# Field-pair products on TensorE: from eight 64x32 tiles to two 64x128 tiles in three of four chunks, with the sums visited two at a time

## The chip, the cores and the metric

The kernel runs on one core of a Trainium2 chip. The metric is the device time of one execution in microseconds. The core's engines are TensorE (PE in the rows; PEld is its weight load), VectorE (DVE), ScalarE (ACT), GpSimd (POOL), and SyncE (SP), which only issues transfers. They run their own instruction lists and meet at semaphores.

## What is computed

A recommendation tower over 2048 samples, all in fp32. 32 fields are looked up in 32 tables of 64 columns. For each of the 496 pairs of fields (p, q) with its own 64x64 matrix the kernel needs one number for each sample, and three dense layers follow:

```python
e = jnp.stack([tbl_0[ids[:, 0]], ...], axis=1)               # 2048 x 32 x 64
p, q = e[:, rows, :], e[:, cols, :]                           # all pairs, 496
pij = jnp.einsum('bpe,dpe,bpd->bp', p, kernel, q)             # kernel 64 x 496 x 64
z = pij @ W.T + b                                             # W 256 x 496
h = jnp.concatenate([z, dense_ctx], axis=1)                   # 256 + 16
h = jnp.maximum(h @ W_top1 + b_top1, 0.0)                     # 512
h = jnp.maximum(h @ W_top2 + b_top2, 0.0)                     # 256
y = h @ W_top3                                                # 1
```

## The kernel before

**Chunks.** The samples go in four chunks of 512. Two fields make a "double": an array of 128 partitions (2 fields x 64) by 512 samples, `emb_t`. There are 16 doubles. The work of chunk i is 92 slots, 32 batches, 46 sums and one join; the layers of chunk i run inside chunk i+1, those of the last chunk at the end.

**A slot** (`slot`, L775) takes a pair of doubles (m, j). TensorE multiplies the two fields of double m by their matrices against the two fields of j: two products with 64 rows contracted and 128 outputs, one from partitions 0 to 63 into one PSUM bank, one from partitions 64 to 127 into the next. It is written as eight matmuls on tiles of 64 rows by 32 columns. VectorE then multiplies both banks by double j (`multiply`, L656) into `prod`, a ring of 12 blocks, two for a slot. Four slots of a chunk have `j` None: pairs within a double, where the eight tiles read different doubles; VectorE does these in four quarter operations (L653).

**A batch** (`batch`, L789) does the same for one 128-sample tile of double m against four doubles at once, with the samples as stationary operand and the matrices moving. VectorE multiplies (L667), and ScalarE adds up over 64 columns (`reduce`, L586).

**A sum** (`sum_quad`, L818) takes a quad, the four blocks of two slots, and adds each over its 64 rows with eight matmuls on 64x32 tiles against a selection vector, into `sums` in PSUM. `join` (L801) adds the batches' sums there on 128x32 tiles, and ScalarE copies `sums` out. The layers (L861), the turns (transposes of gathered doubles, L747) use the full 128x128 array.

**What sets the order.** `program()` writes one list of steps, and each engine walks it. After each unit (slot or batch) at position `at` it appends the sums that are due: a quad is due SUM_LAG = 4 units after its last slot. PSUM results of slots, batches and turns share a ring of RING = 3 pairs of banks: a unit waits on TensorE until the unit three before it has been read (`ring_free`). The ring of `prod` holds three quads: VectorE's slot of quad q waits until quad q-3 has been summed:

```python
wait(dve, s_summed, quad - PROD_QUADS + 1)
dve.wait_ge(s_bilinear, g + 1)
```

**Gathers.** GpSimd issues indirect DMAs (L501), 8 for a double, for chunk 0 at the start and for chunks 1, 2 and 3 while the chunk before runs (paced against `s_bilinear`). So gathers run in chunks 0, 1 and 2 and none in chunk 3.

Of the kernel before, what the change touches and what calls it, by code (L numbers as in the profile page):

```python
# [8 lines left out]
EMB = 64  # L9
# [6 lines left out]
P = 128  # L16
# [6 lines left out]
NCHUNKS = len(CHUNKS)  # L23
# [48 lines left out]
NQUADS = NBLOCKS // 4  # L72
assert NBLOCKS % 4 == 0 and 2 * NBLOCKS + BATCHED == 496
GROUP_QUADS = 32
HALVES = 2
QUARTER = 32
NGROUPS = -(-NQUADS // GROUP_QUADS)

RING = 3
SUM_LAG = 4  # L80
PROD_BLOCKS = 12
PROD_QUADS = PROD_BLOCKS // 4
BATCH_PRODS = 3
TURNED_BEFORE = 2
REDUCE_LAG = 2
# [26 lines left out]

BATCHED_AT = NQUADS - (NGROUPS - 1) * GROUP_QUADS
BATCHED_ROWS = BATCHED // (HALVES * 4)
# [61 lines left out]
def sum_rows():  # L176
    rows = [0] * (NSUMS * P)
    for n in range(NBLOCKS):
        quad = n // 4
        for half, pair in enumerate(block_pairs(n)):  # L180
            rows[(quad // GROUP_QUADS * HALVES + half) * P + n % 4 * 32 + quad % GROUP_QUADS] = pair_index(*pair)
    for m in BATCHED_ROWS_OF:
# [38 lines left out]
def program():  # L221

    steps = [("turn", 0, (j, 1)) for j in range(LOOKED_UP)] + [("fold", 0, 0)]
    turned = LOOKED_UP
    sums, reduces = [], []
    for at, (kind, i, which) in enumerate(ALL_UNITS):
        if i == 0:
            needed = max(row_of(unit) for unit in ALL_UNITS[at:at + TURNED_BEFORE] if unit[1] == 0)
            steps += [("turn", 0, (j, 1)) for j in range(turned, needed + 1)]
            turned = max(turned, needed + 1)  # L230
        steps.append((kind, i, which))
        if kind == "slot":
            quads = [q for q in range(NQUADS) if last_slot_of_quad(q) == which]
            sums += [(at + SUM_LAG, ("sum", i, q)) for q in quads]
            if which == NSLOTS - 1:
                sums.append((at + SUM_LAG + 1, ("join", i, 0)))
            if i > 0 and which in SQUARES:
                steps.append(("squares", i, SQUARES[which]))
            if i + 1 < NCHUNKS and which in SQUARES_EARLY:
                steps.append(("squares", i + 1, SQUARES_EARLY[which]))  # L240
            if i + 1 < NCHUNKS and which in TURNS_EARLY:
                steps.append(("turn", i + 1, (TURNS_EARLY[which], 2)))
            if i > 0 and which in LAYERS:
                first = 2 * LAYERS.index(which)
                steps += [("layer", i - 1, k) for k in range(first, min(first + 2, NOUTS))]
        else:
            reduces += [(at + REDUCE_LAG * (half + 1), ("reduce", i, (*which, half))) for half in range(HALVES)]
        while sums and sums[0][0] <= at:
            step = sums.pop(0)[1]
            if step[0] == "join":  # L250
                steps += [r for _, r in reduces if r[1] == step[1]]
                reduces = [r for r in reduces if r[1][1] != step[1]]
            steps.append(step)
        copy_near = any(due <= at + REDUCE_HOLD and kind == "sum" and (n + 1) % GROUP_QUADS == 0
                        for due, (kind, _, n) in sums)
        while reduces and reduces[0][0] <= at and not copy_near:
            steps.append(reduces.pop(0)[1])
    steps += [step for at, step in reduces] + [step for at, step in sums]

    steps += [("begin", NCHUNKS - 1, k) for k in range(H1_OUTS)] + [("layer", NCHUNKS - 1, k) for k in range(NOUTS)]  # L260
    return steps
# [27 lines left out]
def build(nc, moved, tables, ids, looked_ids, dense_t, k_slots, w_cols, l0_b, w_top1, b_top1, w_top2, b_top2, w_top3, out):  # L289
# [6 lines left out]
    with ExitStack() as ctx:  # L296
# [9 lines left out]
        k_sb = sb("k_sb", [P, NOPERANDS, P])  # L306
        emb_first = sb("emb_first", [P, 2, 4, BATCHED_FIELDS, EMB])
        emb = sb("emb", [P, len(OTHER_DOUBLES), 4, 2, EMB])
        emb_t = sb("emb_t", [P, DOUBLES, COLS])
# [34 lines left out]
        bilinear = psum("bilinear", [P, 2 * RING, COLS])  # L344
        sums = psum("sums", [P, HALVES, COLS])
# [23 lines left out]
        s_bilinear = sem("s_bilinear")  # L369
# [141 lines left out]
        def _(act):  # L511
# [36 lines left out]
            def group_out(i, g):  # L548
                if g < NGROUPS - 1:
                    act.wait_ge(s_summed, i * NQUADS + GROUP_QUADS * (g + 1))  # L550
                else:
# [137 lines left out]
        def _(pe):  # L689
# [33 lines left out]
            def ring_free(kind, i, which):  # L723

                use = RING_USE[kind, i, which] - RING
                if use < 0:
                    return
                if use < LOOKED_UP:

                    pe.wait_ge(s_folded_out, use + 1)  # L730
                kind, i, which = RING_USES[use]
                if kind == "slot":
                    pe.wait_ge(s_prod, i * NSLOTS + which + 1)
                elif kind == "batch":
                    pe.wait_ge(s_batch_prod, BATCH_USE[i, which] + 1)
                elif kind == "turn":
                    pe.wait_ge(s_emb_t, TURN_USE[i, which] + 1)
                else:
                    pe.wait_ge(s_layer_out, i * NOUTS + min(which + 2, NOUTS))
# [25 lines left out]
            def slot(i, s):  # L765
                m, j = SLOTS[s]
                n = cols(i)
                bank = ring_bank("slot", i, s)
                operand = OPERANDS.index((m, j))
                row_ready(("slot", i, s))  # L770
                ring_free("slot", i, s)
                for row in (0, EMB):
                    for col in range(0, P, QUARTER):
                        double = m if j is not None else within_doubles(m, row // EMB)[col // EMB]
                        last = nc.tensor.matmul(bilinear[col:col + QUARTER, bank + row // EMB, 0:n],  # L775
                                                k_sb[row:row + EMB, operand, col:col + QUARTER],
                                                emb_t[row:row + EMB, double, 0:n], start=True, stop=True,
                                                tile_position=(row, col))
                last.then_inc(s_bilinear, 1)

            def batch(i, m, t):

                bank = ring_bank("batch", i, (m, t))
                operand = FIRST_OPERAND[m] + BATCH_DOUBLES[0]
                row_ready(("batch", i, (m, t)))
                ring_free("batch", i, (m, t))
                for row in (0, EMB):
                    for col in range(0, P, QUARTER):
                        last = nc.tensor.matmul(bilinear[col:col + QUARTER, bank + row // EMB, :],  # L789
                                                emb_t[row:row + EMB, m, t * P + col:t * P + col + QUARTER],  # L790
                                                k_sb[row:row + EMB, operand:operand + len(BATCH_DOUBLES), :],
                                                start=True, stop=True, tile_position=(row, col))
                last.then_inc(s_batch, 1)
# [142 lines left out]
```

## Time and profile before

| | |
|---|---|
| median of 3 runs | 808.88 us (808.47 to 809.74) |
| profiled execution, first to last instruction | 1143.7 us |
| its TensorE matmul busy | 1035.1 us (91%) |
| its VectorE busy | 653.4 us (57%) |
| its ScalarE busy | 543.7 us (48%) |
| its GpSimd busy | 466.5 us (41%) |

The profiled execution has no other time than its span; the page states none for what lies around it. It is 334.8 us longer than the median of the runs that were not profiled. So a duration read from the trace has to be taken from a stretch of which one can say that the profile did not stretch it. A fp32 matmul is two records (and two weight loads) in the trace: a slot on eight tiles is 16 matmul records and 16 weight loads. Busy time of TensorE counts overlapping matmuls once.

### The profile page before, as it was taken

To read this page: it belongs to the slowest core of one execution; us is meant where nothing else is said; L and a number is where in the kernel's file an instruction comes from. 1 tells how busy PE (TensorE), PEld (TensorE's weight loads), DVE (VectorE), ACT (ScalarE), POOL (GpSimd) and SP (SyncE) were. 2 spreads that over 40 slices of the span, in tenths; PEclk is the share of its full clock that TensorE was granted. 3 is DMA by queue.
4 is the path that set the end of the run, shared out by engine and by line. 5 is a ranking of instruction groups with operands and counts; after the bars stand their busy time and mean duration, and the time that the engine had idled before them with its cause. 6 is when DMAs were issued, how large, how long until landed. Compare 5 with 4: busy or idle time off the path is not lost.

```text
span 1143.7 us, 29606 instructions
## 1 busy us (share of the span) xinstructions
PE 1035.1 (91%) x11668; PEld 365.4 (32%) x11668; DVE 653.4 (57%) x620; ACT 543.7 (48%) x4163; POOL 466.5 (41%) x494
## 2 busy tenths in 40 slices
PE   6896899959899899999899979999889999999998
PEld 2321332203333333333323323333333333333333
DVE  4361663605555545565555554556556596789990
ACT  0000554505555314665556501366555662599992
POOL 6527225265555554455554555445555400000000
PEclk9896898859998899999999999999999899999999
DMA  7701001022122132022121015101521003100000
GB/s 207 289 10 27 10 13 20 11 60 40 20 39 58 38 76 55 18 47 49 40 58 37 20 22 110 20 17 34 107 46 23 18 3 75 22 3 3 3 3 2
DMA packets 115263, 50.04 MB, mean 44 GB/s; under 512 B 85362, under 2 KB 104562, under 8 KB 114612
## 3 DMA queue, kind: packets, MB, share of 16 engines
q1 hardware_dynamic: 97048, 28.99, 10.6%
q0 software_dynamic: 15616, 16.02, 7.1%
q10 hardware_dynamic: 2460, 3.15, 0.9%
q8 instruction: 91, 1.49, 0.6%
q14 instruction: 48, 0.39, 0.1%
HBM read 38.67 MB, written 9.45 MB: 42 GB/s over the span
## 4 chain that ended last, share of the span: by engine, by line
PE 81%; issue 10%; DVE 6%; another core or an unknown queue 1%; DMA 0%; ACT 0%; DVEq 0%
PE bilinear L775 39%; PE sums L818 15%; PE bilinear L789 14%; PE bilinear L861 8%; DVE prod L656 3%; PE bilinear L702 3%; DVE prod L653 1%; DVE batch_prod L667 1%; PE sums L801 1%; PE bilinear L747 1%; PE bilinear L717 1%; DMA batch_prod<-table 0%; PE sums L717 0%; PE bilinear L712 0%
## 5 line engine op out<-in xcount | busy, mean ns | idle before, releaser
L775 PE MATMUL bilinear<-emb_t,k_sb 64*32 64x512 f32 x5888 | 594.0, 617 | 44.3 <-issue 30.2
L586 ACT ACTIVATE batch_prod<-batch_prod 128x64 f32<-128x64 f32 x2048 | 490.4, 242 | 283.9 <-DVE batch_prod L667 231.8
L656 DVE TENSOR_TENSOR prod<-bilinear,emb_t 128x1024 f32<-128x1024 f32 x352 | 418.8, 1216 | 265.9 <-remote 158.8
L501 POOL DMA_INDIRECT emb<-table,ids_sb x360 | 340.1, 945 | 346.1 <-PE bilinear L775 129.3
L586 ACT ACTIVATION_READ_ACCUMULATOR batch_prod<-batch_prod 128x1 f32 x2048 | 384.7, 188 | 5.4 <-issue 5.1
L818 PE MATMUL sums<-prod,row_sel 64*32 64x512 f32 x2944 | 294.3, 614 | 7.2 <-issue 4.4
L775 PEld LDWEIGHTS bilinear<-emb_t,k_sb 64*32 64x32 f32 x5888 | 161.8, 108 | 370.0 <-issue 306.0
L789 PE MATMUL bilinear<-k_sb,emb_t 64*32 64x512 f32 x2048 | 236.0, 606 | 31.9 <-issue 28.6
L667 DVE TENSOR_TENSOR batch_prod<-bilinear,emb_first 128x1024 f32<-128x1024 f32 x128 | 155.7, 1216 | 140.4 <-remote 126.2
L501 POOL DMA_INDIRECT emb_first<-table,ids_sb x128 | 125.8, 983 | 96.3 <-PE bilinear L775 42.4
L818 PEld LDWEIGHTS sums<-prod,row_sel 64*32 64x32 f32 x2944 | 91.8, 110 | 120.6 <-issue 101.3
L789 PEld LDWEIGHTS bilinear<-k_sb,emb_t 64*32 64x32 f32 x2048 | 57.9, 107 | 156.3 <-issue 123.6
L545 ACT ACTIVATE emb_t<-bilinear 128x512 f32<-128x512 f32 (+1 forms) x22 | 15.7, 713 | 97.9 <-PE bilinear L747 45.8
L861 PE MATMUL bilinear<-sums_sb,w_comb_sb 128*128 128x512 f32 x128 | 56.8, 598 | 0.0
L653 DVE TENSOR_TENSOR prod<-bilinear,emb_t 64x512 f32<-64x512 f32 x64 | 44.1, 689 | 20.8 <-remote 18.8
L567 ACT ACTIVATE h_sb<-bilinear,b_comb_sb 128x512 f32<-128x512 f32 x16 | 11.0, 688 | 86.4 <-PE bilinear L861 55.9
L702 PE MATMUL bilinear<-prod,batch_prod 125*32 125x512 f32 x192 | 32.5, 642 | 11.5 <-issue 11.1
L556 ACT ACTIVATE sums_sb<-sums 128x512 f32<-128x512 f32 x16 | 8.7, 594 | 64.6 <-PE sums L801 45.5
L861 PEld LDWEIGHTS bilinear<-sums_sb,w_comb_sb 128*128 128x128 f32 x128 | 23.7, 190 | 32.5 <-issue 30.6
L861 PE MATMUL bilinear<-h_sb,w_sb 128*128 128x512 f32 x64 | 28.4, 597 | 0.0
L677 DVE STREAM_TRANSPOSE emb_t<-emb 128x512 f32<-128x512 f32 x36 | 25.2, 701 | 0.2
L702 PEld LDWEIGHTS bilinear<-prod,batch_prod 125*32 125x32 f32 x192 | 9.5, 115 | 34.0 <-issue 30.4
(34 smaller groups left out, 125.3 us busy)
## 6 DMA issues: line engine op xcount, KB each, us to landing
moved<-emb SPq DMA_DIRECT2D x36, 256.0 KB
emb<-moved SPq DMA_DIRECT2D x144, 64.0 KB
emb<-table,ids_sb POOLq DMA_INDIRECT x360
emb_first<-table,ids_sb POOLq DMA_INDIRECT x128
k_sb<-k_slots SPq DMA_DIRECT2D x2, 896.0 KB
k_sb<-k_slots SPq DMA_DIRECT2D x1, 1600.0 KB
batch_prod<-table ACTq DMA_DIRECT2D x6, 250.0 KB
k_sb<-k_slots SPq DMA_DIRECT2D x1, 1408.0 KB
```

Of the source, the lines that this page charges most:

```text
L501: nc.gpsimd.indirect_dma_start(fields_of(i, j, t)[:, f % 2, :], None, tables[f], bass.IndirectOffsetOnAxis(ap=ids_sb[:, start + t, f:f + 1 ...
L545: nc.scalar.activation(emb_t[:, j:j + several, 0:n], bilinear[:, bank:bank + several, 0:n], ACT.Copy).then_inc(s_emb_t, 1)
L586: last = nc.scalar.activation(products, products, ACT.Copy, accum_out=batch_sums[:, t, half, row + f:row + f + 1])
L653: last = nc.vector.tensor_tensor(prod[rows, at + half, 0:n], bilinear[rows, bank + half, 0:n], emb_t[by, double, 0:n], ALU.mult)
L656: last = nc.vector.tensor_tensor(prod[:, at:at + 2, 0:n], bilinear[:, bank:bank + 2, 0:n], emb_t[:, j:j + 1, 0:n].to_broadcast([P, 2, n]), ...
L667: nc.vector.tensor_tensor(batch_prod[:, use % BATCH_PRODS, :, :], bilinear[:, bank:bank + 2, :], first.to_broadcast([P, 2, COLS]), ALU.mul ...
L677: nc.vector.transpose(emb_t[:, j, :], emb[:, at, :, :, :].rearrange("p t f e -> p (t f e)")).then_inc(s_squares, 1)
L702: last = nc.tensor.matmul(bilinear[col:col + QUARTER, bank, :], tables_sb[0:TABLE_PARTS, f, k, e:e + QUARTER], one_hot[0:TABLE_PARTS, n % ...
L775: last = nc.tensor.matmul(bilinear[col:col + QUARTER, bank + row // EMB, 0:n], k_sb[row:row + EMB, operand, col:col + QUARTER], emb_t[row: ...
L789: last = nc.tensor.matmul(bilinear[col:col + QUARTER, bank + row // EMB, :], emb_t[row:row + EMB, m, t * P + col:t * P + col + QUARTER], k ...
L818: last = nc.tensor.matmul(sums[32 * b:32 * b + 32, half, 0:n], row_sel[rows, 31 - pos:63 - pos], prod[rows, at + b, 0:n], start=pos == 0, ...
L861: last = nc.tensor.matmul(layer_bank(i, k)[0:weights.shape[1], 0:n], weights, x, start=term == 0, stop=term == LAYER_TERMS[k] - 1)
```

## The change

Three things, all in the chunks 0, 1 and 2 (`GATHERING`) alone:

1. A slot of two different doubles is two matmuls, each on a tile of 64 rows by 128 columns, in place of eight on 64x32. The four slots with `j` None keep their eight.
2. A batch is likewise two matmuls on 64x128 tiles.
3. Sums are due two quads at a time: after the second quad's last slot by VISIT_LAG = 3 units, both in one visit. Each still is eight matmuls on 64x32 tiles.

```diff
+VISIT_LAG = 3
+GATHERING = range(NCHUNKS - 1)
+VISIT_QUADS = 2
...
             quads = [q for q in range(NQUADS) if last_slot_of_quad(q) == which]
-            sums += [(at + SUM_LAG, ("sum", i, q)) for q in quads]
+            for q in quads:
+                if i not in GATHERING:
+                    sums.append((at + SUM_LAG, ("sum", i, q)))
+                elif (q + 1) % VISIT_QUADS == 0:
+                    sums += [(at + VISIT_LAG, ("sum", i, n)) for n in range(q + 1 - VISIT_QUADS, q + 1)]
...
                 ring_free("slot", i, s)
+                if i in GATHERING and j is not None:
+
+                    for row in (0, EMB):
+                        last = nc.tensor.matmul(bilinear[:, bank + row // EMB, 0:n], k_sb[row:row + EMB, operand, :],
+                                                emb_t[row:row + EMB, m, 0:n], start=True, stop=True,
+                                                tile_position=(row, 0))
+                    last.then_inc(s_bilinear, 1)
+                    return
...
                 ring_free("batch", i, (m, t))
+                width = P if i in GATHERING else QUARTER
                 for row in (0, EMB):
-                    for col in range(0, P, QUARTER):
-                        last = nc.tensor.matmul(bilinear[col:col + QUARTER, bank + row // EMB, :],
-                                                emb_t[row:row + EMB, m, t * P + col:t * P + col + QUARTER],
+                    for col in range(0, P, width):
+                        last = nc.tensor.matmul(bilinear[col:col + width, bank + row // EMB, :],
+                                                emb_t[row:row + EMB, m, t * P + col:t * P + col + width],
                                                 k_sb[row:row + EMB, operand:operand + len(BATCH_DOUBLES), :],
                                                 start=True, stop=True, tile_position=(row, col))
```

What TensorE is given in the middle of chunk 1 (from the batch behind slot 42 to slot 49), before; L775 is a slot, L789 a batch, L818 a sum, and the shape is that of the output of one matmul, 32 partitions by 512:

```order
L789 MATMUL bilinear<-k_sb,emb_t 32x512 x8
L775 MATMUL bilinear<-emb_t,k_sb 32x512 x16
L818 MATMUL sums<-prod,row_sel 32x512 x8
L775 MATMUL bilinear<-emb_t,k_sb 32x512 x8
L789 MATMUL bilinear<-k_sb,emb_t 32x512 x8
L775 MATMUL bilinear<-emb_t,k_sb 32x512 x8
L818 MATMUL sums<-prod,row_sel 32x512 x8
L775 MATMUL bilinear<-emb_t,k_sb 32x512 x8
L789 MATMUL bilinear<-k_sb,emb_t 32x512 x8
L818 MATMUL sums<-prod,row_sel 32x512 x8
L775 MATMUL bilinear<-emb_t,k_sb 32x512 x16
```

Here every row has the same shape of tile, and sums come singly between the slots.

The same place of TensorE's list after the change (L783 is a slot on two tiles, L806 a batch, L835 a sum):

```order
L806 MATMUL bilinear<-k_sb,emb_t 128x512 x2
L783 MATMUL bilinear<-emb_t,k_sb 128x512 x6
L806 MATMUL bilinear<-k_sb,emb_t 128x512 x2
L835 MATMUL sums<-prod,row_sel 32x512 x16
L783 MATMUL bilinear<-emb_t,k_sb 128x512 x4
L806 MATMUL bilinear<-k_sb,emb_t 128x512 x2
L783 MATMUL bilinear<-emb_t,k_sb 128x512 x4
L835 MATMUL sums<-prod,row_sel 32x512 x16
```

Slots and batches are now two matmuls of 128 partitions; the shape of the tile changes ahead of each visit of the sums and behind it, and a visit holds 16 matmuls where it held 8.

Further on, in chunk 2, where a turn for the next chunk and a slot with `j` None stand near, after the change (L755 is the turn, L791 a slot with `j` None):

```order
L835 MATMUL sums<-prod,row_sel 32x512 x16
L783 MATMUL bilinear<-emb_t,k_sb 128x512 x2
L755 MATMUL bilinear<-ident,emb_first 128x128 x8
L783 MATMUL bilinear<-emb_t,k_sb 128x512 x6
L791 MATMUL bilinear<-emb_t,k_sb 32x512 x8
L755 MATMUL bilinear<-ident,emb_first 128x128 x8
L835 MATMUL sums<-prod,row_sel 32x512 x16
```

The slot with `j` None has stayed on eight 64x32 tiles, between slots on two tiles of 64x128 and a turn on the whole array.

## Rows read from the trace of the kernel before

**Rows 1.** The page: span, busy time, and the costliest groups of slots, sums and batches

```profile
span 1143.7 us, 29606 instructions
PE 1035.1 (91%) x11668; PEld 365.4 (32%) x11668; DVE 653.4 (57%) x620; ACT 543.7 (48%) x4163; POOL 466.5 (41%) x494
...
L775 PE MATMUL bilinear<-emb_t,k_sb 64*32 64x512 f32 x5888 | 594.0, 617 | 44.3 <-issue 30.2
...
L818 PE MATMUL sums<-prod,row_sel 64*32 64x512 f32 x2944 | 294.3, 614 | 7.2 <-issue 4.4
...
L789 PE MATMUL bilinear<-k_sb,emb_t 64*32 64x512 f32 x2048 | 236.0, 606 | 31.9 <-issue 28.6
```

**Rows 2.** Busy time by stretches: start, chunks 0 to 3, last layers

```profile
core 0: us, PE busy (x) PEld busy (x) DVE busy (x) ACT busy (x) POOL busy (x), PEclk, DMA share, GB/s
0.00:60.30 60.30, 45.41 (x228) 16.52 (x228) 25.08 (x39) 3.08 (x4) 35.71 (x38) 0.92 0.70 235
60.30:390.10 329.80, 284.75 (x2870) 92.12 (x2870) 160.04 (x145) 135.68 (x1041) 159.75 (x170) 0.84 0.15 29
390.10:677.10 287.00, 264.51 (x2853) 95.20 (x2852) 158.99 (x149) 135.20 (x1037) 151.08 (x160) 0.98 0.21 42
677.10:945.50 268.40, 246.77 (x2853) 90.48 (x2852) 159.48 (x149) 134.34 (x1037) 119.98 (x127) 0.97 0.20 41
945.50:1117.00 171.50, 169.14 (x2767) 60.15 (x2760) 149.85 (x142) 129.61 (x1035) 0.00 (x0) 1.00 0.09 18
1117.00:1143.70 26.70, 24.54 (x123) 10.88 (x116) 0.00 (x0) 5.80 (x9) 0.00 (x0) 1.00 0.01 2
```

**Rows 3.** Timeline of TensorE around 226 us: start, length, instructions, idle before

```profile
228.56 1.03 PE L818 MATMUL sums<-prod,row_sel 64*32 64x512 f32 x1 [0.42 <-issue]
229.27 1.01 PE L789 MATMUL bilinear<-k_sb,emb_t 64*32 64x512 f32 x1
230.69 1.04 PE L789 MATMUL bilinear<-k_sb,emb_t 64*32 64x512 f32 x1 [0.40 <-issue]
232.82 1.01 PE L789 MATMUL bilinear<-k_sb,emb_t 64*32 64x512 f32 x1 [1.09 <-issue]
```

**Rows 4.** Timeline of TensorE in chunk 3, around a group of layers

```profile
951.29 1.07 PE L818 MATMUL sums<-prod,row_sel 64*32 64x512 f32 x16
952.15 1.93 PE L775 MATMUL bilinear<-emb_t,k_sb 64*32 64x512 f32 x32
953.87 1.07 PE L818 MATMUL sums<-prod,row_sel 64*32 64x512 f32 x16
954.73 1.07 PE L775 MATMUL bilinear<-emb_t,k_sb 64*32 64x512 f32 x16
955.73 7.13 PE L861 MATMUL bilinear<-sums_sb,w_comb_sb 128*128 128x512 f32 x16
962.79 1.09 PE L775 MATMUL bilinear<-emb_t,k_sb 64*32 64x512 f32 x16
963.67 0.64 PE L818 MATMUL sums<-prod,row_sel 64*32 64x512 f32 x8
```

**Rows 5.** Timeline of the weight loads at the same place

```profile
955.73 0.30 PEld L861 LDWEIGHTS bilinear<-sums_sb,w_comb_sb 128*128 128x128 f32 x2 [0.84 <-issue]
956.26 0.19 PEld L861 LDWEIGHTS bilinear<-sums_sb,w_comb_sb 128*128 128x128 f32 x1 [0.24 <-issue]
956.69 0.19 PEld L861 LDWEIGHTS bilinear<-sums_sb,w_comb_sb 128*128 128x128 f32 x1 [0.24 <-issue]
```

**Rows 6.** Timeline of TensorE around a pair of turns

```profile
929.76 1.09 PE L747 MATMUL bilinear<-ident,emb_first 128*128 128x128 f32 x8 [0.63 <-DVE batch_prod L667]
930.78 1.09 PE L818 MATMUL sums<-prod,row_sel 64*32 64x512 f32 x16
```

**Rows 7.** Timeline of VectorE in chunk 3, one slot or batch after the other

```profile
1029.28 2.35 DVE L656 TENSOR_TENSOR prod<-bilinear,emb_t 128x1024 f32<-128x1024 f32 x2
1031.54 1.21 DVE L667 TENSOR_TENSOR batch_prod<-bilinear,emb_first 128x1024 f32<-128x1024 f32 x1
1032.67 2.34 DVE L656 TENSOR_TENSOR prod<-bilinear,emb_t 128x1024 f32<-128x1024 f32 x2
1034.93 1.21 DVE L667 TENSOR_TENSOR batch_prod<-bilinear,emb_first 128x1024 f32<-128x1024 f32 x1
1036.07 3.47 DVE L656 TENSOR_TENSOR prod<-bilinear,emb_t 128x1024 f32<-128x1024 f32 x3
```

More of the change, by code:

```diff
@@ L74 @@
 GROUP_QUADS = 32
+assert NQUADS % 2 == 0 and GROUP_QUADS % 2 == 0
 HALVES = 2
```

## The prediction, on record before the changed kernel was run

> **What bounds the kernel now.** I read the profile in this order: the page's busy times, busy time by stretch, then TensorE's timeline at two places that behave differently. On the page TensorE is busy 91% of the span, VectorE 57%, ScalarE 48%, GpSimd 41% [rows 1], so TensorE is the engine to follow. But the span, 1143.7 us, is 334.8 us above the median of the unprofiled runs, 808.9 us. Something in it isn't there when nobody profiles, and I must find out where before a price can be read.
>
> The stretches say where. I cut them at the joins, so that each holds one chunk. Chunk 3 takes 171.5 us; chunks 1 and 2, with nearly the same number of matmul records (2853 against 2767), take 287.0 and 268.4 us, and chunk 0 329.8 us [rows 2]. What differs is that GpSimd gathers in chunks 0 to 2 (127 to 170 instructions) and not in chunk 3. The timeline in the worst place of chunk 0 shows single matmuls 0.7, 1.4 and 2.1 us apart, idle put down to "issue", that is, nothing the profile knows of [rows 3]. In chunk 3 a visit of eight tiles (16 records) takes (954.73 - 951.29) / 4 = 0.86 us, whether slot or sum, one right behind the other [rows 4]. That is the pace of TensorE itself, and there the profile stretches nothing.
>
> So what would an unprofiled run take if chunks 0 to 2 went at the pace of chunk 3? Chunks 1 and 2: 171.5 us, and each has a pair of turns twice, 1.02 us [rows 6] and some 0.15 for the entry, together 2.3: 173.8 each. Chunk 0 has no layers: less four groups of layers, 28 matmuls, 28/8 x 7.06 = 24.7 [rows 4], plus 4 x 0.14 of entry, and plus 13 single turns at about 0.8 (half of 1.02, and 0.3 for entry and exit) and two pairs at 1.3: 171.5 - 25.3 + 13 = 159. With the start (60.3) and the last layers (26.7) [rows 2]: 60.3 + 159 + 2 x 173.8 + 171.5 + 26.7 = 765. The median is 808.9. **44 us are left over.** They hold whatever lies around the span, waits of chunk 0 for its gathers, and at most the rest is the issue stall of rows 3 as far as an unprofiled run has it. The profiled chunks 0 to 2 lose 885.2 - 506.6 = 379 us in all; so at least 335 of these are the profile's own. This is the number on which the change is decided, and it is an upper bound, not a measurement.
>
> **The change, part by part.**
>
> *Slots and batches on two tiles.* 88 slots and 32 batches in each of three chunks, 360 units, go from 8 matmuls to 2. The matmul columns don't change: each of the two tiles streams 512 columns twice, as each of the eight did. The eight tiles of 64 rows and 32 columns run at once: 16 records in 0.86 us, where the full array takes 7.06 / 8 = 0.88 us for two records [rows 4]. If two row tiles of 64x128 run at once too, a unit is 0.86 us as before: nothing won or lost. Bounds: 0.86 (both at once) and 1.72 us (one after the other). I take 0.86, since the eight tiles include both halves of the rows, and these overlap now.
>
> The weight load is 128 columns in place of 32. At 128 columns it takes 0.19 us and hides under the matmul of 0.43 us ahead of it: loads at 956.26 and 956.69 are 0.43 apart, and the layers lose nothing to them [rows 5]. In "TensorE: Matmul & The Clock Gate" (Part 3, The mechanism) the Trainium skill says that a weight load overlaps running matmuls only when its row group differs. By that rule each of the two records of a tile would show its load, 0.19 us. This trace disagrees: the full array has one row group, and its loads overlap. The rival below prices it all the same.
>
> *Changes of the tile's shape.* Before, slots, batches and sums all were on 64x32, and the shape changed only for turns, joins and layers: 70 times by the order of the steps. Now it changes around every visit of the sums, and around the slots with `j` None: 203 times. 133 more, 66.5 there and back. The price stands in the trace where layers break the stream of 64x32 tiles. Going in: the slot at 954.73 should be followed at 955.59 and is at 955.73, 0.14 late. Inside: the first two loads are not hidden, the second load of the following pair stands 0.53 behind and not 0.43, 0.10. Going out: 16 records at 0.43 are 6.86, and the next slot starts 7.06 behind, so 0.10 beyond that first 0.10; and the first slot then takes 0.88, 0.02 more [rows 4, 5]. Together **0.36 us there and back**. With two tiles to load the second one's first load may add another 0.10: 0.46. So 66.5 x 0.36 = 24 to 66.5 x 0.46 = 31 us. I take 26, nearer to the price that was measured. Below, it would be less where TensorE waits anyway and drains in that wait; chunk 3 has few such waits (169.14 busy of 171.5, [rows 2]), so I give no more than a third for it, 16 us as the low end. The Trainium skill, "TensorEngine Tiling (Array Packing)", Key Properties, says that changing the tiling mode, not merely the tile, drains TensorE. The 0.14 and 0.10 us are what that costs here; without that rule the change would look free.
>
> *Sums by two.* Same number of sums, 46 a chunk. What moves is when VectorE gets work. VectorE takes (1036.07 - 1029.28) / 6 = 1.13 us for a unit [rows 7]. In the middle of a chunk four slots carry 1.74 batches with them: 5.74 units, 6.5 us of VectorE. TensorE has 5.74 x 0.86 + 2 x 0.86 = 6.66, and 7.0 with 0.36 of shape changes. So TensorE stays the bound by 0.5 us. But it now does two sums and the change of shape at a stretch, 2.1 us, and 5.74 units at a stretch, 4.9, in which VectorE (1.13 a unit against 0.86) falls behind by 0.27 x 4.74 = 1.3 us. The ring allows a unit's product to be 1.72 us late; the product itself takes 1.13, so 0.6 us of lag are free, and 0 to 0.7 us per visit are waits for the ring. The other ring, of products, is as tight: the slot ahead of the visit waits on VectorE until the first quad of that visit is summed, 1.2 us later, which is about when VectorE gets to it. Bounds: 0 and 69 visits x 0.3 = 21. I take 5.
>
> *Fewer instructions.* 360 units x 12 matmul records and as many weight loads: 8640 of 23336 TensorE instructions go. If the left-over 44 us hold issue stalls, this is what cures them: a unit then needs 8 instructions to be let through and not 32. Bounds: 0 and 44. I put 10 us down to what surrounds the span and to chunk 0's waits for gathers, and of the 34 I take half, 17. This is the weakest term: no row separates them. The page named first gives TensorE's queue a depth of 64; at 8 instructions a unit it would hold eight units where it held two, which speaks for the upper half, and no run here shows it.
>
> **Sum.** Against the profiled execution: its span should fall a lot, since 335 us and more of it are the profile's stalls per instruction and the instructions of chunks 0 to 2 are nearly halved; I expect 950 to 1060 us. That says nothing of the median. Against the median: 808.9 + 26 (shapes) + 5 (ring) - 17 (issue) = **823 us**, slower by 1.7%.
>
> **Rivals.**
>
> *A, faster.* The unprofiled issue stalls are real and make up most of the 44 us. For it: the stalls come exactly where gathers run, and the stages without them go at TensorE's own pace [rows 2, 3, 4]. Against: 335 of 379 us are certainly the profile's. It turns at 31 us recovered (26 + 5). With 36 recovered and shape changes at 24, without ring waits: 808.9 + 24 - 36 = 797. Chance 0.28.
>
> *B, cancels.* Recovery equals the cost: 807 to 811. Chance 0.07.
>
> *C, VectorE's waits.* The visits of two quads cost their upper bound: 808.9 + 26 + 21 - 17 = 839. For it: VectorE's 6.5 us lie so near TensorE's 7.0. Chance 0.07.
>
> *D, the tiles don't overlap.* If two 64x128 tiles ran one after the other: 360 x 0.86 = 310 more, about 1130. If weight loads of 128 columns weren't hidden: 360 x 2 x 0.19 = 137 more, about 960. The rows on the full array speak against both. Chance 0.03.
>
> My forecast has 0.55.
>
> **Numbers.** 0.2% (1.6 us) is about what a measurement of this kernel tells from no change. Slower: forecast, C and D, 0.65. Same: 0.07. Faster: 0.28. Own range of the forecast: 808.9 + 16 + 0 - 12 = 813 to 808.9 + 31 + 5 - 8 = 837. The range for all reaches into A to 797, and to 838 above; what lies outside (A below 797, D, half of C) is below 0.2.
>
> **What the profile after would show.** Slots and batches of 4 records, start to start 0.86 us (D: 1.7 or 1.24). From a slot into a sum and back about 0.14 + 0.1 and 0.1 us late. 14,700 weight loads and matmuls in all in place of 23,336. Chunk 3 as before, 171 us. VectorE waiting for TensorE about 1 to 2 us at each visit. Chunks 1 and 2 nearer to 180 us if the stalls go with the instructions. I would be wrong in sign if the unprofiled issue stalls exceed 31 us, which the time alone will tell; and wrong in size if changes of shape between two row-tiled modes cost less than those to the full array.

## The result

The changed kernel takes 845.41 us (844.68 to 846.78, 4 runs) against 808.67 us; the ratio is 1.0455 (95% interval 1.044 to 1.047). It is 36.7 us slower. The forecast was 823 us, slower by 1.7%: right in sign, less than half in size, and outside the range. One execution of the run "pairs of sums without the new tiles" below took 1588.33 us where its others took about 830, at a granted clock of 1.00, and is left out of that run's time.

The page of the changed kernel, span and busy times, and three of its groups (L783 is a slot on two tiles, L835 a sum, L878 a layer):

```profile
span 845.0 us, 20966 instructions
PE 789.9 (93%) x7348; PEld 277.3 (33%) x7348; DVE 646.4 (77%) x620; ACT 538.9 (64%) x4163; POOL 466.1 (55%) x494
...
L783 PE MATMUL bilinear<-emb_t,k_sb 64*128 64x512 f32 x1056 | 268.1, 613 | 12.2 <-DVE prod L664 5.2
...
L835 PE MATMUL sums<-prod,row_sel 64*32 64x512 f32 x2944 | 183.3, 594 | 2.0 <-DVE prod L664 1.8
...
L878 PE MATMUL bilinear<-sums_sb,w_comb_sb 128*128 128x512 f32 x128 | 59.9, 622 | 24.6 <-DMA sums_sb<-dense_t 24.5
```

The profiled execution is one of the four that were timed, at 846.78 us. So this profile is not stretched, and 1.8 us lie around the span. The group of L878 (layers) holds what the stretched profile of before doesn't show: 24.5 us of TensorE idle, waiting for a transfer of the dense columns (`dense_t`, the 16 inputs that join the layers).

The stretches of the changed kernel, cut at its joins as in [rows 2]: start, chunks 0 to 3, last layers.

```profile
0.00:43.00 43.00, 33.05 (x226) 10.96 (x226) 24.06 (x38) 3.08 (x4) 30.40 (x33) 1.00 0.84 278
43.00:230.00 187.00, 178.74 (x1380) 61.75 (x1380) 158.42 (x146) 134.71 (x1041) 136.57 (x145) 1.00 0.21 47
230.00:451.60 221.60, 193.17 (x1420) 66.48 (x1412) 156.87 (x149) 132.84 (x1037) 167.48 (x178) 0.94 0.33 65
451.60:645.10 193.50, 189.66 (x1468) 65.84 (x1460) 156.62 (x149) 132.83 (x1037) 131.64 (x140) 1.00 0.29 58
645.10:816.60 171.50, 169.13 (x2764) 60.09 (x2756) 150.47 (x142) 129.61 (x1035) 0.00 (x0) 1.00 0.09 18
816.60:845.00 28.40, 26.19 (x124) 12.20 (x116) 0.00 (x0) 5.79 (x9) 0.00 (x0) 0.94 0.01 2
```

Chunk 3, which the change doesn't touch, has its 171.5 us again. Chunk 2 takes 193.5 us where the pace of chunk 3 gave 173.8, and chunk 1 221.6. The start is 43.0 us and not 60.3: the old profile had stretched that too. The last layers take 28.4 us at a granted clock of 0.94 where they took 26.7 at 1.00; the change doesn't touch them.

TensorE in chunk 1 of the changed kernel, where it runs into the first layers of chunk 0:

```profile
235.69 3.70 PE L783 MATMUL bilinear<-emb_t,k_sb 64*128 64x512 f32 x16
239.39 1.96 PE L878 MATMUL bilinear<-sums_sb,w_comb_sb 128*128 128x512 f32 x4
265.85 7.92 PE L878 MATMUL bilinear<-sums_sb,w_comb_sb 128*128 128x512 f32 x12 [24.50 <-DMA sums_sb<-dense_t]
```

And SyncE's queue at that time (L453 and L458 are `move`, L472 the dense columns; a double is "moved" when SyncE rearranges what was gathered for it):

```profile
257.60 0.38 SPq L453 DMA_DIRECT2D moved<-emb  x1
259.92 1.90 SPq L458 DMA_DIRECT2D emb<-moved  x4
261.86 2.44 SPq L472 DMA_DIRECT2D sums_sb<-dense_t  x8
```

SyncE issues in order. The program puts the moves of all doubles below 11 for the next chunk ahead of the eight small dense transfers (`MOVED_EARLY = 11`), and the move of double 10 waits for its gathers. GpSimd issues these at one pace, 1.25 us each, nothing in between:

```profile
252.60 0.95 POOL L509 DMA_INDIRECT emb<-table,ids_sb  x1 [0.30 <-issue]
253.85 0.94 POOL L509 DMA_INDIRECT emb<-table,ids_sb  x1 [0.30 <-issue]
255.10 0.95 POOL L509 DMA_INDIRECT emb<-table,ids_sb  x1 [0.30 <-issue]
```

So TensorE gets past its first layers at a time that GpSimd sets. If the kernel before has the same wait, then much of its left-over time is this and no issue stall, and what the change costs in chunk 0 is mostly free. That was theory W. The rival, S: the left-over was issue stalls, and the change costs alike in each chunk.

### The profile page after: what moved, and what is told of

Read it like the earlier page. It is cut to its first block, busy times and chain, and to the rows that moved or that the text cites. A ratio compares the mean times of both kernels' runs of the same rounds, so it can differ in the third digit from the quotient of the medians.

```text
span 845.0 us, 20966 instructions
## 1 busy us (share of the span) xinstructions
PE 789.9 (93%) x7348; PEld 277.3 (33%) x7348; DVE 646.4 (77%) x620; ACT 538.9 (64%) x4163; POOL 466.1 (55%) x494
## 4 chain that ended last, share of the span: by engine, by line
PE 76%; DVE 11%; issue 6%; POOL 4%; DMA 2%; SPq 0%; DVEq 0%; ACT 0%; POOLq 0%
PE bilinear L783 24%; PE sums L835 18%; PE bilinear L806 12%; PE bilinear L878 10%; PE bilinear L791 8%; DVE prod L664 5%; POOL emb L509 3%; PE bilinear L710 3%; DVE prod L661 2%; DVE batch_prod L675 2%; DMA sums_sb<-looked_ids 1%; POOL emb_first L509 1%; PE sums L818 1%; DVE w_comb_sb L644 1%; PE bilinear L755 1%
## 5 line engine op out<-in xcount | busy, mean ns | idle before, releaser
L594 ACT ACTIVATION_READ_ACCUMULATOR batch_prod<-batch_prod 128x1 f32 x2048 | 390.2, 191 | 0.0
L783 PE MATMUL bilinear<-emb_t,k_sb 64*128 64x512 f32 x1056 | 268.1, 613 | 12.2 <-DVE prod L664 5.2
L835 PE MATMUL sums<-prod,row_sel 64*32 64x512 f32 x2944 | 183.3, 594 | 2.0 <-DVE prod L664 1.8
L783 PEld LDWEIGHTS bilinear<-emb_t,k_sb 64*128 64x128 f32 x1056 | 90.2, 185 | 172.8 <-issue 85.3
L806 PE MATMUL bilinear<-k_sb,emb_t 64*32 64x512 f32 (+1 forms) x896 | 138.0, 601 | 2.5 <-DVE prod L661 2.0
L791 PE MATMUL bilinear<-emb_t,k_sb 64*32 64x512 f32 x1664 | 104.1, 591 | 1.6 <-DVE prod L661 1.3
L835 PEld LDWEIGHTS sums<-prod,row_sel 64*32 64x32 f32 x2944 | 48.1, 106 | 116.7 <-issue 102.9
L878 PE MATMUL bilinear<-sums_sb,w_comb_sb 128*128 128x512 f32 x128 | 59.9, 622 | 24.6 <-DMA sums_sb<-dense_t 24.5
L806 PEld LDWEIGHTS bilinear<-k_sb,emb_t 64*32 64x32 f32 (+1 forms) x896 | 42.1, 140 | 81.3 <-issue 43.6
L791 PEld LDWEIGHTS bilinear<-emb_t,k_sb 64*32 64x32 f32 x1664 | 30.0, 106 | 62.9 <-issue 37.6
L661 DVE TENSOR_TENSOR prod<-bilinear,emb_t 64x512 f32<-64x512 f32 x64 | 44.1, 689 | 5.7 <-PE sums L835 2.4
L553 ACT ACTIVATE emb_t<-bilinear 128x512 f32<-128x512 f32 (+1 forms) x22 | 15.5, 711 | 46.8 <-PE bilinear L755 40.4
L878 PEld LDWEIGHTS bilinear<-sums_sb,w_comb_sb 128*128 128x128 f32 x128 | 24.8, 199 | 59.3 <-issue 55.5
L710 PE MATMUL bilinear<-prod,batch_prod 125*32 125x512 f32 x192 | 24.2, 637 | 10.0 <-DVE prod L630 10.0
L878 PE MATMUL bilinear<-h_sb,w_sb 128*128 128x512 f32 x64 | 28.4, 597 | 0.0
```

The costliest lines, as they stand in the source:

```text
L553: nc.scalar.activation(emb_t[:, j:j + several, 0:n], bilinear[:, bank:bank + several, 0:n], ACT.Copy).then_inc(s_emb_t, 1)
L594: last = nc.scalar.activation(products, products, ACT.Copy, accum_out=batch_sums[:, t, half, row + f:row + f + 1])
L661: last = nc.vector.tensor_tensor(prod[rows, at + half, 0:n], bilinear[rows, bank + half, 0:n], emb_t[by, double, 0:n], ALU.mult)
L710: last = nc.tensor.matmul(bilinear[col:col + QUARTER, bank, :], tables_sb[0:TABLE_PARTS, f, k, e:e + QUARTER], one_hot[0:TABLE_PARTS, n % ...
L783: last = nc.tensor.matmul(bilinear[:, bank + row // EMB, 0:n], k_sb[row:row + EMB, operand, :], emb_t[row:row + EMB, m, 0:n], start=True, ...
L806: last = nc.tensor.matmul(bilinear[col:col + width, bank + row // EMB, :], emb_t[row:row + EMB, m, t * P + col:t * P + col + width], k_sb[ ...
```

## The experiments

Each run is compared with runs of the kernel before on the same chip (808.4 to 808.9 us).

**One chunk at a time.** `GATHERING = range(NCHUNKS - 1)` is replaced.

```diff
-GATHERING = range(NCHUNKS - 1)
+GATHERING = (0,)
```

> The change in chunk 0 alone. Theory W (the kernel before waits in chunk 1, in the first layers, for the small transfers of the dense columns, which stand on SyncE's queue behind moves that wait for gathers; that wait ends at a time that GpSimd sets, near 264 us, so what is lost ahead of it is free): 808 to 811 us, and in the profile a wait for sums_sb<-dense_t of 24 to 28 us. Rival S (no such wait before; the left-over time of before was issue stalls, and the change costs about the same in each chunk): a third of the 36.7 us, 821 us.

Measured: 813.23 us, ratio 1.0056 (1.0035 to 1.0078), above the range of W and far below S. The wait is there, 23.7 us.

```diff
-GATHERING = range(NCHUNKS - 1)
+GATHERING = (2,)
```

> The change in chunk 2 alone, behind that wait. Theory W: nothing absorbs it; the profile of the changed kernel shows chunk 2 at 193.5 us against 174 by the pace of chunk 3, so 808.7 + 18 to 20 = 827 us. Rival S: 821 us.

Measured: 824.35 us, ratio 1.0195 (1.0170 to 1.0219), between the two, so the time alone doesn't decide. This profile shows chunks 0 and 1 as they are in the kernel before, unstretched, then the changed chunk 2:

```profile
43.00:222.90 179.90, 166.43 (x2868) 60.76 (x2850) 157.97 (x145) 134.10 (x1041) 134.77 (x144) 0.98 0.22 49
222.90:430.80 207.90, 180.59 (x2812) 63.54 (x2804) 156.41 (x149) 131.53 (x1037) 157.00 (x168) 0.93 0.34 69
430.80:624.40 193.60, 189.76 (x1472) 65.93 (x1468) 156.31 (x148) 132.85 (x1037) 143.50 (x152) 1.00 0.30 60
```

Its TensorE stops in the same layers, with unchanged chunks ahead of them:

```profile
233.11 1.98 PE L878 MATMUL bilinear<-sums_sb,w_comb_sb 128*128 128x512 f32 x4
260.34 8.36 PE L878 MATMUL bilinear<-sums_sb,w_comb_sb 128*128 128x512 f32 x12 [25.24 <-DMA sums_sb<-dense_t]
```

25.2 us, before any changed instruction. It is larger than anything S leaves room for, and S falls. The unchanged chunk 2 is in the profile of the run with chunk 0 alone:

```profile
434.20:612.70 178.50, 176.85 (x2860) 62.84 (x2852) 156.34 (x149) 131.52 (x1037) 134.97 (x143) 1.00 0.32 64
```

193.6 - 178.5 = 15.1 us for one changed chunk. And chunk 0 costs 7.1 us of its own (187.0 in the changed kernel against 179.9). It costs less than chunk 2, and TensorE was idle there for 13.5 us before (179.9 - 166.4) and for 8.3 after; that this idle time took up the difference is not shown. With chunk 0 alone 4.8 us reach the end. Why these, when GpSimd sets the time? Because its own chain has slipped. GpSimd in chunk 0 of the changed kernel:

```profile
129.93 0.94 POOL L509 DMA_INDIRECT emb<-table,ids_sb  x1 [0.30 <-issue]
136.47 0.94 POOL L509 DMA_INDIRECT emb<-table,ids_sb  x1 [5.60 <-PE bilinear L755]
```

The gathers of double 15 wait for the turn of double 12 (`GATHER_LEAD = 3`), and TensorE, later in chunk 0, is 5.3 us late with it. With chunk 0 as before there is no such wait (131.17 follows 129.93 in the profile of the run with chunk 2 alone). The last gather of all is still 5.3 us later (624.66 against 619.37).

**The dense transfers early.** In the kernel before, for chunk 0:

```diff
-                        if j < MOVED_EARLY:
+                        if j < (BATCH_DOUBLES[-1] if i == 0 else MOVED_EARLY):
...
-                        if j >= MOVED_EARLY:
+                        if j >= (BATCH_DOUBLES[-1] if i == 0 else MOVED_EARLY):
```

> The kernel before with the dense transfers of chunk 0 issued ahead of the move of double 7 (the moves for doubles 7 to 10 of chunk 1 come behind them). Theory W: the wait in the layers goes, and the next one is that of VectorE for double 7 at slot 8, until about 236 us in place of 264: 25 us less, 783 to 790 us. Rival S: no change, 808.7 us.

Measured: 788.71 us, ratio 0.9758 (0.9735 to 0.9781). The wait has gone from chunk 1, and part of it is back a chunk later, for the same transfers of the next chunk (L861 is the layer in this kernel):

```profile
412.35 1.98 PE L861 MATMUL bilinear<-sums_sb,w_comb_sb 128*128 128x512 f32 x4
420.18 7.12 PE L861 MATMUL bilinear<-sums_sb,w_comb_sb 128*128 128x512 f32 x12 [5.84 <-DMA sums_sb<-dense_t]
```

The same edit on the changed kernel:

> The changed kernel with the dense transfers of chunk 0 ahead of the move of double 7, as in the run on the kernel before. Its profile shows a wait of 24.5 us there, and chunk 0 ends so late (230 us) that double 7 is there at slot 8: the whole wait goes, 845.4 - 24.5 = 821 us. If the 37 us of the change came from this wait growing, the gap to the kernel before with the same edit (788.7 us) would shrink; by the sum over chunks it stays above 30 us.

Measured: 817.57 us, ratio 1.0115 (1.0097 to 1.0133). The whole wait goes, as expected, and 3.3 us more. It is 28.9 us above the kernel before with the same edit, where more than 30 was expected; that one has kept the 5.8 us wait of chunk 2 and this one has not, so the gap is not a clean price of the change.

And on the kernel before both waits taken away:

```diff
-MOVED_EARLY = 11
+MOVED_BEFORE_DENSE = (7, 9, 11)
...
-                        if j < MOVED_EARLY:
+                        if j < MOVED_BEFORE_DENSE[i]:
...
-                        if j >= MOVED_EARLY:
+                        if j >= MOVED_BEFORE_DENSE[i]:
```

> The kernel before with the dense transfers of chunk 0 ahead of the move of double 7 and those of chunk 1 ahead of the move of double 9. With chunk 0 alone the profile shows a second wait, of 6 to 8 us, for the dense transfers in the first layers of chunk 2: that goes, 788.7 - 7 = 782 us. If the moves that come later then hold VectorE up: 785 to 789 us.

Measured: 781.81 us, ratio 0.9666 (0.9646 to 0.9687), 3.3% faster than the kernel before and 7.5% than the changed one. This is the version that beats both.

Now neither side has a dense wait, and the change still costs 817.57 - 781.81 = 35.8 us. Chunk 1 of the changed kernel and of the kernel before, both without the wait:

```profile
229.70:424.20 194.50, 190.41 (x1421) 65.66 (x1414) 156.94 (x149) 132.87 (x1037) 147.13 (x156) 1.00 0.34 71
```

```profile
223.95:402.60 178.65, 176.67 (x2864) 62.96 (x2859) 156.59 (x149) 131.53 (x1037) 135.01 (x144) 1.00 0.35 70
```

15.9 us, as in chunk 2. So the dense wait explains the time that was left over, and hardly anything of the 36.7 us.

**What the 15 us in a chunk are.** First the pairs of sums without the new tiles:

```diff
-                if i in GATHERING and j is not None:
+                if False:
...
-                width = P if i in GATHERING else QUARTER
+                width = QUARTER
```

> Sums by two quads in chunks 0 to 2, but slots and batches on eight 64x32 tiles as before. If the waits for VectorE (the ring of banks) come from the visits of two quads: half of the cost of a chunk, some 8 us in each of chunks 1 and 2, 822 to 826 us. If they come from the changes of shape and from weight loads of 128 columns that show: at most 2 us a chunk, 808 to 812 us. Chunk 0 is hidden by theory W in both.

Measured: 829.98 us, ratio 1.0260 (1.0229 to 1.0292). This was above both expectations, nearer to the first. Chunk 2 in its profile:

```profile
444.30:632.10 187.80, 182.74 (x2864) 59.50 (x2856) 156.62 (x149) 132.50 (x1037) 136.91 (x145) 1.00 0.31 62
```

187.8 - 178.5 = 9.3 us by pairing the sums alone, and 193.5 - 187.8 = 5.7 more with the tiles. VectorE and the weight loads of TensorE at one visit, in the same profile:

```profile
587.07 1.23 DVE L664 TENSOR_TENSOR prod<-bilinear,emb_t 128x1024 f32<-128x1024 f32 x1 [0.63 <-PE bilinear L791]
588.21 1.22 DVE L675 TENSOR_TENSOR batch_prod<-bilinear,emb_first 128x1024 f32<-128x1024 f32 x1
588.34 0.18 PEld L791 LDWEIGHTS bilinear<-emb_t,k_sb 64*32 64x32 f32 x16 [0.77 <-DVE prod L664]
589.48 0.18 PEld L806 LDWEIGHTS bilinear<-k_sb,emb_t 64*32 64x32 f32 x16 [0.95 <-DVE batch_prod L675]
590.61 0.18 PEld L791 LDWEIGHTS bilinear<-emb_t,k_sb 64*32 64x32 f32 x16 [0.95 <-DVE prod L664]
```

VectorE runs out of work while TensorE does two sums (0.63 us idle before 587.07). Then it is the slower one: TensorE's units start at 588.34, 589.48 and 590.61, 1.13 apart, VectorE's pace, and each waits for the bank that VectorE has still to read. For three units, until the next visit, TensorE doesn't get its own pace of 0.86. The prediction had this mechanism and gave it 5 us in all.

Is it the ring of banks, or VectorE held by the ring of products?

```diff
-VISIT_LAG = 3
+VISIT_LAG = 2
```

> Pairs of sums on eight 64x32 tiles, due two units after the second quad's last slot in place of three. If the pairs cost by the ring of three pairs of banks (VectorE behind after a visit, then 1.13 us a unit and not 0.86), the place of the visit does not matter: 829 to 833 us as with three. If they cost by the ring of products (VectorE held until the first quad of the visit is summed), two units take that hold away: 808 to 822 us.

Measured: 824.34 us, ratio 1.0190 (1.0170 to 1.0210), below the range of the first and above that of the second. Chunk 2 goes from 187.8 to 185.9 us only. Most of the other gain lies in chunk 1 (218.2 to 213.5 us), 3.5 of it in a shorter dense wait (24.4 against 27.9). So some 2 of the 9.3 us in a chunk go with the place of the visit, which speaks for the ring of banks in the rest; that these 2 are the ring of products isn't shown.

Then VectorE's time itself. Two kernels in which its slot multiply covers 256 of 512 samples, so half of each slot's products are stale:

```diff
+                    h = n // 2
-                    last = nc.vector.tensor_tensor(prod[:, at:at + 2, 0:n], bilinear[:, bank:bank + 2, 0:n],
-                                                   emb_t[:, j:j + 1, 0:n].to_broadcast([P, 2, n]), ALU.mult)
+                    last = nc.vector.tensor_tensor(prod[:, at:at + 2, 0:h], bilinear[:, bank:bank + 2, 0:h],
+                                                   emb_t[:, j:j + 1, 0:h].to_broadcast([P, 2, h]), ALU.mult)
```

> The pairs of sums on eight 64x32 tiles, with VectorE multiplying only the first 256 of the 512 samples of each slot (the other half of prod keeps old values; TensorE's work is whole). VectorE then takes about 0.6 us for a slot and is never behind. If the pairs cost only by VectorE's lag through the rings: chunk 2 of the profile within 1 us of the next kernel's. If a visit of two costs TensorE something by itself: the 9.3 us stay.

> The kernel before with the same cut of VectorE's slot multiply. TensorE is the bound in chunks 1 and 2 by its columns, so by the lag theory little changes here: chunk 2 goes from 178.5 to about 174 us, and the time, still with the wait for the dense transfers in chunk 1, to 800 to 805 us.

Measured: 804.99 and 798.46 us (the second a little below the 800 to 805 expected), 6.5 apart, where pairs and before are 21.5 apart at full work. Chunk 2 of the one and of the other:

```profile
429.70:608.20 178.50, 175.67 (x2860) 62.85 (x2855) 113.12 (x149) 131.61 (x1037) 134.92 (x144) 1.00 0.32 64
```

```profile
425.30:600.70 175.40, 174.65 (x2858) 64.15 (x2856) 114.82 (x148) 131.38 (x1037) 132.73 (x141) 1.00 0.32 65
```

3.1 us in place of 9.3. So two thirds of the pairs' cost goes with the length of VectorE's slot multiply. Within 1 us was expected; a visit of two sums by itself doesn't cost 9.3. What is left stands for the most part at a slot with `j` None, whose four quarter operations were not cut, and at two turns. The longest waits of TensorE's loads in that chunk are these (L661 is the quarter operation, L553 ScalarE's copy of a turn):

```profile
510.85 0.18 PEld L792 LDWEIGHTS bilinear<-emb_t,k_sb 64*32 64x32 f32 x16 [1.22 <-DVE prod L661]
...
594.97 0.18 PEld L792 LDWEIGHTS bilinear<-emb_t,k_sb 64*32 64x32 f32 x16 [1.97 <-ACT emb_t L553]
...
601.98 0.21 PEld L792 LDWEIGHTS bilinear<-emb_t,k_sb 64*32 64x32 f32 x16 [2.21 <-issue]
```

The kernel before with the same cut has the last two as well, each 0.9 us shorter (1.06 and 1.29), and not the first.

**The tiles.** The new tiles with the sums one by one, as before:

```diff
-VISIT_LAG = 3
+VISIT_LAG = 4
...
-VISIT_QUADS = 2
+VISIT_QUADS = 1
```

> The changed kernel with one quad per visit, due after four units as before: the shape changes twice as often, VectorE gets its work as evenly as before. If the pairs' waits for the ring are the larger part of the cost (9.3 of 15 us in chunk 2 of the profiles) and 0.46 us is the price of a change there and back: 44 visits x 0.46 = 20 us in chunk 2 in place of 15, and the same in chunk 1, so 808.4 + 5 + 40 = 850 to 856 us. If the changes of shape hide in waits for the ring as they partly do with the pairs: 835 to 843 us.

Measured: 839.55 us, ratio 1.0386 (1.0369 to 1.0403), in the second of the two ranges. Twice as many changes of shape, and still 5.9 us faster than the change as made. Chunk 2 takes 190.9 us, 12.4 above the unchanged one, for some 45 changes there and back: 0.28 us each. Pairing, which halves these, costs more than it saves. The two costs don't simply add: pairing costs 9.3 us in chunk 2 with the old tiles and 2.6 with the new ones (193.5 - 190.9), so how the 15 us are split depends on which part is added first.

Then slots and batches on four 64x64 tiles, with the pairs:

> The changed kernel with slots and batches on four 64x64 tiles in place of two 64x128; the shape changes at the same places. Pairs alone gave 831.0, the change 845.4. If the 14 us between them are the drain at a change of shape, which any other shape pays: 842 to 846 us. If they are weight loads of 128 columns that show after a wait or a change (0.10 us against 0.03 for 32 columns): about half way, 836 to 840 us.

```diff
-                        last = nc.tensor.matmul(bilinear[:, bank + row // EMB, 0:n], k_sb[row:row + EMB, operand, :],
-                                                emb_t[row:row + EMB, m, 0:n], start=True, stop=True,
-                                                tile_position=(row, 0))
+                        for col in range(0, P, EMB):
+                            last = nc.tensor.matmul(bilinear[col:col + EMB, bank + row // EMB, 0:n],
+                                                    k_sb[row:row + EMB, operand, col:col + EMB],
+                                                    emb_t[row:row + EMB, m, 0:n], start=True, stop=True,
+                                                    tile_position=(row, col))
...
-                width = P if i in GATHERING else QUARTER
+                width = EMB if i in GATHERING else QUARTER
```

Measured: 842.13 us, ratio 1.0416 (1.0399 to 1.0433). Of the 15.4 us between pairs alone and the change, loads half as wide give back 3.3. The rest would be the drain at a change of shape, that is, TensorE emptying itself before the other shape starts. This is what is left when the loads are taken off, at the edge of the first range; no run takes the drain away by itself.

**Without gathers.** The change in the last chunk alone:

```diff
-GATHERING = range(NCHUNKS - 1)
+GATHERING = (3,)
```

> The change in chunk 3 alone, in which nothing is gathered, on VectorE nothing waits for a move at its start, and the profile of before was not stretched. If the cost has nothing to do with gathers: the same 15 us as in chunk 2, 171.4 becomes 186 us and the time 823 to 825 us. If gathers make part of it (instructions held up, transfers into the arrays that TensorE reads): less than 10 us, under 819 us.

Measured: 823.47 us, ratio 1.0188 (1.0171 to 1.0205); chunk 3 takes 186.7 us in place of 171.5. The 15 us of a chunk have nothing to do with gathers.

## Why the prediction was wrong in size

**The step that failed is "fewer instructions", -17 us.** It rested on the 44 us left over between the median and a floor, and the prediction put most of them down to issue stalls. Nothing was recovered. By the unstretched profiles above, with the true start the floor is 748 us and the left-over 61. It is chunk 0 (179.9 against 159: 21, of which TensorE is idle for 13.5), the dense wait (25.2), the rest of chunk 1 (207.9 - 25.2 - 173.8: 9, some 3 of it at half the clock behind the wait), 4.7 in chunk 2 (178.5 against 173.8) and 1.8 around the span. That adds up to the 61. What the 7.5 us in chunk 0 beyond its idle time and the 5 us in each of chunks 1 and 2 are isn't taken apart; that fewer instructions don't win them back is shown, since changed chunks only got longer. Waits for gathers in chunk 0 were named, with 10 us for them and the surroundings together. The dense wait was left out of the sum, though the order of SyncE's queue stood in the code.

The premise ahead of this step, that 335 us of the long span are the profile's own, is weaker than it was put. That the span doesn't stand for the usual time is borne out; that profiling made it long is not shown, since one of 1588.33 us occurred without being the profile that was kept.

**The ring was mis-sized: 5 us taken, 9.3 measured in chunk 2 and about 9 in chunk 1** (218.2 less its wait of 27.9, against 205.2 less 23.7: 8.8). The prediction's bound per visit, 0 to 0.7 us, held: 9.3 / 23 = 0.4. It then cut this to 0.3 at the top and to 0.07 at the value taken, without a row for either. Rival C, with 21 us, was nearest. Its reason, that VectorE's time lies so near TensorE's, is what the half-length multiply showed.

**The changes of shape: 26 us taken, 12.5 seen in chunks 1 and 2.** In chunk 2 of the changed kernel, TensorE from a slot through a visit to the next batch:

```profile
602.37 1.13 PE L783 MATMUL bilinear<-emb_t,k_sb 64*128 64x512 f32 x4
603.43 1.95 PE L835 MATMUL sums<-prod,row_sel 64*32 64x512 f32 x32
605.30 1.99 PE L783 MATMUL bilinear<-emb_t,k_sb 64*128 64x512 f32 x8
607.13 1.02 PE L806 MATMUL bilinear<-k_sb,emb_t 64*128 64x512 f32 x4
```

and the weight loads of the two slots behind the visit:

```profile
605.30 0.30 PEld L783 LDWEIGHTS bilinear<-emb_t,k_sb 64*128 64x128 f32 x4 [0.84 <-issue]
605.84 0.19 PEld L783 LDWEIGHTS bilinear<-emb_t,k_sb 64*128 64x128 f32 x2 [0.24 <-issue]
606.27 0.19 PEld L783 LDWEIGHTS bilinear<-emb_t,k_sb 64*128 64x128 f32 x2 [0.24 <-issue]
```

The visit takes 1.87 for 1.72 of columns. The two slots behind it take 1.83 for 1.72: the first load isn't hidden, 605.30 to 605.84 where the next stand 0.43 apart. The slot ahead of the visit takes 1.06 for 0.86, of which I put 0.10 down to its own first load, as it had waited for the ring. So 0.15 + 0.11 + 0.10 = 0.36 there and back at this visit, as read from the layers. Over a chunk it is less: 0.28 on average with single visits, and with pairs 5.7 us in chunk 2 and 6.8 in chunk 1 (221.6 - 24.5 against 218.2 - 27.9), not 8.7 each. That part of it lies in waits for the ring is the likely reason, and not shown; chunk 0's share ran into the dense wait.

**The tiles overlap**, as forecast: a batch and the slot behind it start 0.85 apart in the best place (607.13 to 607.98 in the same timeline), and rival D falls. **The loads of 128 columns** are hidden in the stream, by the same pace, while the first load of a unit behind a gap shows, with about 0.10 us. The prediction counted this only at changes of shape. The Trainium skill's sentence that loads overlap only for another row group ("TensorE: Matmul & The Clock Gate", Part 3, The mechanism) is, taken alone, not borne out by this trace; the same section also lets a load into the background weight buffer run ahead, and that agrees with the loads 0.43 us apart. The Trainium skill's rule that changing the mode drains ("TensorEngine Tiling (Array Packing)", Key Properties) agrees with the rows above: 0.15 us in and out of the visit and 0.10 ahead of it.

**The span** was expected at 950 to 1060 us, because the stretch was thought to go with the number of instructions. It doesn't: the profile of the kernel before with the dense transfers early has the same 23,336 TensorE instructions and a span of 786.3 us against 788.7 unprofiled.

The sum in the prediction's terms, as measured and with the pairs put first: changes of shape 12.5, ring 18, chunk 0 by way of later gathers 5, issue 0: 36 us of the 36.7. The forecast had 26 + 5 - 17. So the shapes were 13 too high, and the ring 13 too low, which cancel by luck; what makes the miss is the 17 us that weren't there and the 5 of chunk 0.

## What to carry to other kernels

Where a profile's span is far above the unprofiled time, no share of the difference may be given to the kernel, and none of its waits taken as complete: look in the code for what a late transfer stands behind on its queue. A wait that another engine's chain ends makes losses ahead of it free only as far as that chain doesn't slip with them: here 4.8 us got through. When two engines run at nearly the same pace through a ring of three, work out what grouping the work of one does to the other before counting what it saves: here 0.4 us a visit, against 0.28 on average for the change of shape that it spares.

## What the runs showed of the hardware

The 24.5 us wait of TensorE costs more than its length. In the changed kernel the 12 records behind it take 7.92 us where 16 take 7.06 in [rows 4]. Late in the wait and in the first 4.2 us behind it the granted clock is 0.50, so TensorE stood at 1.2 and not 2.4 GHz:

```profile
260.00:265.80 5.80, 0.00 (x0) 0.00 (x0) 0.00 (x0) 0.00 (x0) 4.48 (x5) 0.50 0.46 79
265.80:270.00 4.20, 4.15 (x5) 1.85 (x6) 0.00 (x0) 0.36 (x1) 3.06 (x4) 0.50 0.38 89
273.80:276.00 2.20, 2.20 (x34) 0.69 (x35) 1.11 (x1) 0.69 (x1) 1.87 (x2) 1.00 0.17 34
```

That is about 2.6 us, and they go with the wait: with the dense transfers early the changed kernel's clock is 1.00 throughout, and it gained 27.8 us where the wait was 24.5.

The stretched profile was one execution's. The spans of the thirteen profiles taken after it all lie within 0.4% of their kernel's time, among them six with all slots, batches and sums on 64x32 tiles and the same gathers. What stretched it stays open: single instructions let through every 0.7 us, while GpSimd gathered [rows 3].
